# Gram products head by head, a new order of the fill, and a new order and split at the end of stage one

## What was changed

The Gram product of the batches from 3 on runs all four row tiles of one head before the next head, and waits for the second addition only ahead of the third head. The first Gram product is no longer split around the key sums and has fewer fillers ahead of it; VectorE's order in the fill is another. The value product puts the constant row behind three tiles in batch 0, behind one in the last batch, and behind two else. At the end of stage one the weight matrices of batch 6 are made ahead of the last scores, the transposes of batch 7 come behind the value product of batch 6, the last additions alternate with maxima, and three pieces of w1 instead of two are rounded by ScalarE and VectorE.

```diff
@@ -113,6 +113,7 @@
         ones = cut(P)
         w_stage = flat[:, 2 * CH * CW:]
         w_rounded = w_stage.bitcast(I16)
+        CAST = 3
         w2f = w2q[:, :].bitcast(F32)
         Tn_sb = w2f[:, 0:1024].rearrange("p (j e) -> p j e", e=P)
         W2o = w2f[:, 1024:2048].rearrange("p (j e) -> p j e", e=P)
@@ -361,10 +362,10 @@
 
             def load_w2(q):
 
-                if q < PIECES - 2:
+                if q < PIECES - CAST:
                     sp.wait_ge(w1q_done, q + 1)
                 else:
-                    sp.wait_ge(w1v_done, q - PIECES + 3)
+                    sp.wait_ge(w1v_done, q - PIECES + CAST + 1)
                 sp.dma_start(w_stage[:, bass.ds(q * PW, PW)].rearrange("p (k n) -> p k n", n=D),
                              w2_v[q]).then_inc(w2_in[2 * q // PIECES], 16)
 
@@ -603,7 +604,7 @@
                         shift_w1(q)
                         integer_w1(q)
                     rstd_out(b)
-                    for q in range(4, PIECES - 2):
+                    for q in range(4, PIECES - CAST):
                         shift_w1(q)
                         integer_w1(q)
                 if b == B:
@@ -769,17 +770,15 @@
                 if b == B - 3:
                     key_copy(B - 1)
                 squares(b, range(NT))
-            weights_out(B - 2, range(1))
             left_rows(B - 1)
-            weights_out(B - 2, range(1, 2))
+            weights_out(B - 2)
             local_out(B - 2)
             exponentials(B - 1)
-            round_w1(PIECES - 2)
-            round_w1(PIECES - 1)
-            squares(B - 2, range(1))
+            for q in range(PIECES - CAST, PIECES):
+                round_w1(q)
             weights_out(B - 1)
             local_out(B - 1)
-            squares(B - 2, range(1, NT))
+            squares(B - 2, range(NT))
             squares(B - 1, range(NT))
             nc.scalar.preload_act_table(ACT.Gelu)
             act.wait_ge(t_done, B)
@@ -944,7 +943,7 @@
 
             def integers_w1(q):
 
-                dve.wait_ge(w1a_step, q - PIECES + 3)
+                dve.wait_ge(w1a_step, q - PIECES + CAST + 1)
                 V.tensor_copy(w1q[:, q * PW:q * PW + PW], w_rounded[:, 2 * q * PW:2 * q * PW + PW]).then_inc(w1v_done, 1)
 
             def w1_scale():
@@ -1014,21 +1013,21 @@
             normalise(0, range(2, NT))
             statistics(1)
             dve.wait_ge(blocks_in, 32)
+            columns(0)
             key_rows(0)
-            columns(0)
             products(0)
-            normalise(1, range(2, 3))
             scores(0)
-            normalise(1, range(3, NT))
+            normalise(1, range(2, NT))
             half_weighted(0)
+            tile_statistics(2, range(1))
             half_weighted(1)
             columns(1)
             key_rows(1)
             products(1)
-            tile_statistics(2, range(1))
+            tile_statistics(2, range(1, 2))
             value_weights(0)
             scores(1)
-            tile_statistics(2, range(1, NT))
+            tile_statistics(2, range(2, NT))
             joined_statistics(2)
             add_product(0, range(NT - 1))
             reciprocals(1)
@@ -1051,29 +1050,30 @@
             columns(B - 1)
             products(B - 1)
             w1_scale()
-            largest_of_tiles(B - 3, range(1))
+            value_weights(B - 2)
             scores(B - 1)
-            value_weights(B - 2)
             constant_row(B - 2)
-            largest_of_tiles(B - 3, range(1, 2))
+            largest_of_tiles(B - 3, range(2))
             reciprocals(B - 1)
             largest_of_tiles(B - 3, range(2, NT))
-            integers_w1(PIECES - 2)
-            add_product(B - 2, range(NT - 1))
-            largest_of_tiles(B - 2, range(1))
-            integers_w1(PIECES - 1)
-            add_product(B - 2, range(NT - 1, NT))
+            add_product(B - 2, range(NT))
+            for q in range(PIECES - CAST, PIECES):
+                integers_w1(q)
             value_weights(B - 1)
             constant_row(B - 1)
-            largest_of_tiles(B - 2, range(1, NT))
-            add_product(B - 1, range(2))
+            largest_of_tiles(B - 2, range(2))
+            add_product(B - 1, range(1))
+            largest_of_tiles(B - 2, range(2, 3))
+            add_product(B - 1, range(1, 2))
+            largest_of_tiles(B - 2, range(3, NT))
+            add_product(B - 1, range(2, 3))
+            largest_of_tiles(B - 1, range(1))
+            add_product(B - 1, range(3, NT))
             dve.wait_ge(ve_done, B - 1)
             V.reciprocal(recs[:, 0:T - 4], ve2[:, 0:T - 4]).then_inc(early_step, 1)
-            add_product(B - 1, range(2, NT))
-            largest_of_tiles(B - 1, range(2))
+            largest_of_tiles(B - 1, range(1, 3))
             dve.wait_ge(sq_done, T)
             V.tensor_scalar(ve2[:, T - 4:T], ssq[:, T - 4:T], 1.0 / D, EPS, ALU.mult, ALU.add).then_inc(last_ve, 1)
-            largest_of_tiles(B - 1, range(2, 3))
             dve.wait_ge(last_ve, 1)
             V.reciprocal(recs[:, T - 4:T], ve2[:, T - 4:T]).then_inc(xs_step, 2)
             largest_of_tiles(B - 1, range(NT - 1, NT))
@@ -1379,28 +1379,36 @@
 
                 return nc.tensor.transpose(spread(bank), column.to_broadcast([P, P]), ident[:, :])
 
-            def gram(b, tiles=range(NT)):
+            def gram(b):
+
+                def block(i, h):
+                    first = h % 2 * P
+                    return nc.tensor.matmul(PS[:, h // 2, h % 2 * (P + 1):h % 2 * (P + 1) + P + 1], q_sb[b % 2][:, i, h, :],
+                                            k_sb[b % 2][:, i, h // 2, first:first + P + 1],
+                                            start=(i == 0 and (b > 2 or h % 2 == 0)), stop=(i == NT - 1),
+                                            skip_group_check=True)
 
                 pe.wait_ge(k_in[b % 2], key_loads(b))
-                wait(pe, x2_done, 4 * (b - 2) + 2)
                 wait(pe, gw_done, 2 * b)
-                for i in tiles:
-                    if b > 2:
-                        pe.wait_ge(q_done, scalar_rows(b - 1) + i + 1)
-                    elif i < 2:
-                        pe.wait_ge(q_done, 2 * b + i + 1)
-                    elif b == 2:
-                        pe.wait_ge(qp_done, i - 1)
-                    else:
-                        pe.wait_ge(qv_done, 2 * b + i - 1)
+                if b > 2:
+                    pe.wait_ge(q_done, scalar_rows(b))
                     for h in range(NH):
-                        first = h % 2 * P
-                        mm = nc.tensor.matmul(PS[:, h // 2, h % 2 * (P + 1):h % 2 * (P + 1) + P + 1], q_sb[b % 2][:, i, h, :],
-                                              k_sb[b % 2][:, i, h // 2, first:first + P + 1],
-                                              start=(i == 0 and h % 2 == 0), stop=(i == NT - 1),
-                                              skip_group_check=True)
-                if NT - 1 in tiles:
-                    mm.then_inc(g_done, 1)
+                        if h % 2 == 0:
+                            pe.wait_ge(x2_done, 4 * (b - 2) + h // 2 + 1)
+                        for i in range(NT):
+                            mm = block(i, h)
+                else:
+                    wait(pe, x2_done, 4 * (b - 2) + 2)
+                    for i in range(NT):
+                        if i < 2:
+                            pe.wait_ge(q_done, 2 * b + i + 1)
+                        elif b == 2:
+                            pe.wait_ge(qp_done, i - 1)
+                        else:
+                            pe.wait_ge(qv_done, 2 * b + i - 1)
+                        for h in range(NH):
+                            mm = block(i, h)
+                mm.then_inc(g_done, 1)
 
             def key_sums(b):
 
@@ -1459,8 +1467,9 @@
                                               skip_group_check=True)
                     return mm
 
-                tile(0, True)
-                tile(1, True)
+                lead = 3 if b == 0 else 1 if b == B - 1 else 2
+                for i in range(lead):
+                    tile(i, True)
                 if 0 < b < B - 2:
                     rank_terms(b + 1)
                 pe.wait_ge(row_done, b + 1)
@@ -1468,13 +1477,12 @@
                     pe.wait_ge(w1_step, 4 * NH + 2)
                 for i in range(NT):
                     mm = nc.tensor.matmul(PS[:, OUT_BANK[i], :], first_row[32 * i:32 * i + 32, :],
-                                          c_sb[32 * i:32 * i + 32, :], start=(i >= 2), stop=(i < 2), skip_group_check=True)
-                    if i < 2:
+                                          c_sb[32 * i:32 * i + 32, :], start=(i >= lead), stop=(i < lead),
+                                          skip_group_check=True)
+                    if i < lead:
                         mm.then_inc(o_done, 1)
-                tile(2, False).then_inc(o_done, 1)
-                if b == B - 2:
-                    turn_weights(B - 1)
```

(16 more changed lines are left out.)

## What the kernel has to compute

```python
def _channel_attention(qm, km, vm, scale):      # over features, not rows
    scores = jnp.einsum('bhdn,bhen->bhde', qh, kh) * scale
    attn = jax.nn.softmax(scores, axis=-1)
    out = jnp.einsum('bhde,bhen->bhdn', attn, vh)
...
att = attention(q*wqg+bqg, k*wkg+bkg, v*wvg+bvg) + attention(q*wql+bql, k*wkl+bkl, v*wvl+bvl)
x = x + tanh(g_xattn[0]) * (2.0 * att * wp + bp)          # q = layernorm(x), k = v = ctx
...
def _qlinear(x2d, w, b):                        # integers of max |x| / 127
    xq, sx = _quant_per_tensor(x2d); wq, sw = _quant_per_tensor(w)
    return (jnp.matmul(xq, wq.T) + b[None, :]) * (sw * sx)
x = x + tanh(g_ffn[0]) * _qlinear(gelu(_qlinear(layernorm(x), w1, b1)), w2, b2)
```

## Where the time went without the edit

| | |
|---|---|
| time, median of 3 runs | 363.75 us (362.92 to 363.86) |
| the profiled execution's own time | 364.23 us |
| span of its profile | 361.4 us |
| TensorE (PE) busy | 347.0 us (96%) |
| VectorE (DVE) busy | 317.5 us (88%) |
| ScalarE (ACT) busy | 288.8 us (80%) |
| GpSimd (POOL) busy | 153.5 us (42%) |
| granted TensorE clock, mean | 0.995 of full speed |

### Profiler output for the unedited kernel

How to read it: one execution, slowest core, us unless ns; L and a number is a source line. 1 busy time by engine, 2 the same in 40 slices (tenths; PEclk the granted TensorE clock), 3 DMA queues, 4 the chain that set the end, 5 groups by cost and what they waited for, 6 DMA issues and landing times.

```text
span 361.4 us, 6527 instructions
## 1 busy us (share of the span) xinstructions
PE 347.0 (96%) x2344; PEld 236.7 (66%) x2344; DVE 317.5 (88%) x608; ACT 288.8 (80%) x497; POOL 153.5 (42%) x175
## 2 busy tenths in 40 slices
PE   8998999999998989999999999999999999999995
PEld 2576887887876775554444444444548888888884
DVE  3588998998999788999996967988779999999995
ACT  1566889889898855879788989898799999999520
POOL 2656697697799970069637347440000000000000
PEclk9899999999999999999999999999999999999999
DMA  7999999664311453857779992300383999995126
GB/s 223 371 390 405 405 349 333 226 233 149 117 46 73 144 207 132 334 239 326 293 290 358 344 414 64 116 0 2 122 373 113 344 421 424 424 421 233 70 116 233
DMA packets 25986, 89.22 MB, mean 247 GB/s; under 512 B 2465, under 2 KB 14241, under 8 KB 17506
## 3 DMA queue, kind: packets, MB, share of 16 engines
q1 hardware_dynamic: 25296, 88.35, 63.7%
q10 hardware_dynamic: 658, 0.46, 0.4%
HBM read 57.35 MB, written 31.46 MB: 246 GB/s over the span
## 4 chain that ended last, share of the span: by engine, by line
PE 71%; DVE 15%; ACT 8%; issue 4%; POOL 1%; DVEq 0%; ACTq 0%; POOLq 0%
PE PS L1648 20%; PE PS L1603 15%; PE PS L1398 8%; PE PS L1457 7%; DVE hmax L1169 6%; ACT ring L825 5%; PE PS L1601 4%; PE PS L1443 4%; PE PS L1376 3%; PE PS L1470 3%; DVE hmax L960 2%; PE PS L1409 2%; PE PS L1432 2%; DVE ring L1138 2%; PE PS L1421 2%
## 5 line engine op out<-in xcount | busy, mean ns | idle before, releaser
L805 ACT ACTIVATE ring<-PS,bias,sc 128x512 f32<-128x512 f32 x128 | 98.8, 779 | 16.9 <-PE PS L1601 4.5
L1169 DVE TENSOR_REDUCE hmax<-ring 128x1 f32<-128x2048 f32 x30 | 66.5, 2270 | 2.7 <-ACT ring L805 2.7
L825 ACT ACTIVATE ring<-ring,sc 128x2048 int16<-128x2048 f32 x29 | 55.6, 1986 | 0.0
L1603 PE MATMUL PS<-mid,w1q 128*128 128x512 bf16 x256 | 55.4, 379 | 0.0
L1601 PE MATMUL PS<-mid,w1q 128*128 128x512 bf16 x244 | 53.7, 379 | 0.5 <-DVE mid L1156 0.5
L1603 PEld LDWEIGHTS PS<-mid,w1q 128*128 128x128 bf16 x256 | 25.0, 98 | 30.2
L1601 PEld LDWEIGHTS PS<-mid,w1q 128*128 128x128 bf16 x244 | 23.6, 98 | 28.8 <-ACT ring L805 0.9
L1648 PE MATMUL PS<-w2q,ring 128*128 128x256 f16 x336 | 39.0, 273 | 0.0
L1648 PEld LDWEIGHTS PS<-w2q,ring 128*128 128x128 f16 x336 | 32.9, 98 | 4.0
L1299 DVE SCALAR_TENSOR_TENSOR X<-PS,sc,X 128x512 f32<-128x512 f32 x48 | 35.3, 747 | 0.0
L1457 PEld LDWEIGHTS PS<-w2q,ring 128*128 128x128 f32 x256 | 29.9, 192 | 7.2 <-issue 7.2
(11 more groups left out here) (158 smaller groups left out, 636.0 us busy)
## 6 DMA issues: line engine op xcount, KB each, us to landing
spilled_hidden<-ring SPq DMA_DIRECT2D x20, 1024.0 KB, 4.4
ring<-spilled_hidden SPq DMA_DIRECT2D x20, 1024.0 KB, 9.0
ring<-in_ctxT SPq DMA_DIRECT2D x8, 1024.0 KB, 5.7
ring<-in_ctx SPq DMA_DIRECT2D x8, 896.0 KB, 7.1
X<-in_x SPq DMA_DIRECT2D x7, 1024.0 KB, 8.9
out<-X SPq DMA_DIRECT2D x7, 1024.0 KB, 9.6
ring<-in_w1T SPq DMA_DIRECT2D x4, 1024.0 KB, 11.6
ring<-in_w2T SPq DMA_DIRECT2D x8, 512.0 KB, 4.1
```

The costliest lines, as they stand in the source:

```text
L805: nc.scalar.activation(ring[:, s * CH + c, (h % CH) * N:(h % CH + 1) * N], PS[:, hidden_bank(s, h), :], ACT.Gelu, scale=SC1, bias=bias1[:, ...
L825: nc.scalar.activation(ring16[:, s * CH + c, 0:CW], ring[:, s * CH + c, :], ACT.Copy, scale=ISH).then_inc(hy_done, n)
L1169: V.tensor_reduce(hmax[:, bass.ds(CH * g + c, 1)], ring[:, s * CH + c, :], AX.X, ALU.max, apply_absolute_value=True).then_inc(hm_done, 1)
L1603: mm = nc.tensor.matmul(hidden.rearrange("p (i t w) -> p i t w", i=NT, t=NT), w, turned_block(g, k), start=(k == 0), stop=(k == NH - 1))
```

## Timing with the edit

Faster: a run takes 0.91% less time than it did.

| | before | after | ratio, 95% interval |
|---|---|---|---|
| median, first comparison | 363.81 us (4 runs) | 360.54 us (4 runs) | 0.9909 [0.9888, 0.9930] |
| median, side by side with two of the experiments | 363.49 us (14 runs) | 360.81 us (5 runs) | 0.9928 [0.9904, 0.9951] |
| span of the profile | 361.4 us | 358.7 us | |
| TensorE busy | 347.0 us (96%) | 345.3 us (96%) | |
| VectorE busy | 317.5 us (88%) | 318.9 us (89%) | |

The kernel is faster by 2.7 to 3.3 us. The busy times hardly differ: waits went, not work. Three marks of the two traces cut the way into stage two into three parts; all numbers are differences of start times in microseconds.

A forecast was written before the change was run, and what follows sets the result against it. TensorE was taken to bound stage one nearly everywhere and stage two: 363.75 - 1.2 (steady loop) - 1.0 (fill) - 0.9 (end of stage one) = 360.65 us. Predicted 360.7 us, range 359.2 to 362.5 us, chance of faster 0.83.

The forecast's parts named there:

- steady loop: Stage one's iterations: head by head, the Gram product drops its 0.29 us wait in four iterations, about 1.2 us won.
- fill: Start of stage one: one tile of statistics fewer ahead of the third Gram product, 0.77 us wait filled; 1.0 us won.
- end of stage one: Batch 6's value product no longer waits 1.00 us for weight products; ScalarE's squares sooner, third rounding about 1.1 us; 0.9 won.
- Stage two keeps what is won: Stage two, after stage one: bound by TensorE, so all that is won ahead of it stays.
- The other side: Rival: ScalarE's later last squares and first Gram product at half clock lose 2 us against 0.5 won, 365.2 us; slower 0.07.

## Review

### Why the prediction was right in sum and not in its steps

The prediction said 363.75 - 1.2 (steady loop) - 1.0 (fill) - 0.9 (end of stage one) = 360.65 us. Measured were 360.54 against 363.81 us and, in a second comparison, 360.81 against 363.49. The main cause is that waits in stage one went, in three places of similar size: by the rows of the two traces 0.55 us in the fill, 0.82 us in the steady loop and 0.95 us at the end, 2.32 us in all, and TensorE in stage two hands it on unchanged (its last addition starts 2.33 us sooner). The rows show 2.32 us won where the prediction counted 3.1, so that its time is met so closely by the first comparison (3.27 us) is in part luck. Putting the Gram product's old order back alone cost 0.99 us of the steady stretch, putting the last scores first again alone cost 1.11 us of the end.

**Stage two keeps what is won: right.** From VectorE's first quantisation with the new scale to the last addition it is 219.2 us in both traces.

**Steady loop, 1.2 us: the mechanism was right, the size wasn't.** Head by head the Gram product should no longer wait for the second of two additions. The wait of 0.29 us ahead of each Gram product is gone, and with the order row by row and the wait for both additions put back it returned (0.33 us, released by VectorE's addition). The step that failed is "VectorE and ScalarE still idle about 1 us in each iteration and should keep up". ScalarE's idle 0.92 us wasn't slack: it is a wait inside a ring, since its squares wait for VectorE's fourth addition, which stood behind reciprocals, which wait for ScalarE's exponentials. That ring takes 13.68 us; TensorE alone goes round in 13.43, as the first iteration shows. Where the reciprocals were moved behind the fourth addition, TensorE's new wait of 0.26 us for the weights vanished, but an iteration still took 13.62 us, because the weights' transposes then waited for GpSimd, which waits for the reciprocals. So the three middle iterations won 0.20 us each (13.68 instead of 13.88), not 0.29; the first, which the ring doesn't hold yet, won 0.45; and the last, which had no such wait to lose, paid 0.25 for the new one. Their sum, 0.82 us, is close to four times 0.20 by chance.

**Fill, 1.0 us: too high.** Right was that the first columns, VectorE's step on the first Gram product's sums, can't come before about 17 us (16.77) and that nearly all of the 2.45 us won there is given back by batch 1's columns (0.11 left). The term was one tile of statistics fewer ahead of the third Gram product and a wait of 0.77 us filled. The statistics came 0.83 us sooner, but the sum left out that GpSimd takes batch 0's constant row first and reaches them 0.3 us late, and a wait of 0.59 us for normalised rows stands ahead of the Gram product where the 0.77 was filled; 0.55 us was left, between traces that both had half clock in this stretch. Between traces at full clock it was 0.2 to 0.6 us, so the term remains the least certain one.

**End of stage one, 0.9 us: right in sum (0.95), by a wrong account.** Making batch 6's weights ahead of the last scores was counted as the source and is a necessary part, but alone, in the kernel before, it made the kernel slower (365.44 us against 363.49): in its trace VectorE's last addition of batch 6 stood behind casts, TensorE idled 2.43 us, and the clock halved. With the old order of the last additions and maxima alone put back, the end took 0.49 us longer. The third piece of rounding was booked as ScalarE's cost "in return", and there the sign was wrong: with two pieces the end took 0.59 us longer (361.52 us against 360.81), because GpSimd's sixth piece then runs beside VectorE's small operation behind the last square, which took 0.96 us instead of 0.16. ScalarE paid nothing for the third piece, since it waits for batch 7's transposes anyway; VectorE paid 0.28 us. The losses of the three undone alone (1.11, 0.49, 0.59) sum to more than the 0.95 won in all; the parts need each other and can't be added.

**The other side (fewer fillers leave the first Gram product at half clock, and later last squares): in part real.** In the changed kernel's first trace the first Gram product did start at half clock and took 4.5 us instead of 3.8, but VectorE was still busy with batch 1's statistics until 16.87, so it cost nothing. In one other execution with the same fill, in which rows of batch 0 came 1.2 us late, it did cost: TensorE idled, the product took 6.12 us, VectorE waited 1.07 us for it, and batch 2's Gram product came 2.0 us later than in that trace, the late rows included. An execution of the old fill with rows about as late kept full clock and reached that point 1.35 us sooner. How often the new fill meets this isn't known. The last squares came sooner and not later: the last one starts 24.74 us behind the last Gram product instead of 25.38.

What stays open is the size of the fill's part, which parts of the new order at the end would be enough, and why the first comparison of times shows 3.3 us where the rows show 2.3; the second, 2.7 us, agrees with them within its interval.

### What to carry to other kernels

An engine that idles a little in each round of a loop has slack only if what it waits for doesn't in turn wait for it: follow the wait round before you say that it keeps up. When an operation is moved forward in one engine's list, look at what every list behind it must hand over next; a reorder that is good as a set can lose as a single part. And ask of each small operation on the last chain whether VectorE and GpSimd will be at work at the same time there.

### What the runs showed of the hardware that wasn't expected

A VectorE operation on 128x4 numbers took 0.96 us instead of 0.16 while GpSimd's 128x1024 operation ran, and both ended within 0.03 us of each other (132.01 and 131.98). GpSimd's took its usual 1.04 us, so this looks like a wait and not like a shared rate. The profile books it as VectorE's busy time, so no list of waits shows it. The Trainium skill, "SBUF — State Buffer", section "SBUF: two separate sides", says that the port pair that these two engines share is an exclusive lock, held for a whole instruction, while the other blocks; for VectorE it names operations in a two-port mode or with two inputs in SBUF. The trace agrees with the block here (0.80 us more); in which mode this operation ran no run shows. By that page, as an estimate, such a collision can cost up to GpSimd's whole operation, 1.04 us here. In the changed kernel VectorE's third cast took 1.26 us instead of 0.41 to 0.44 beside a GpSimd operation that took 1.54 us instead of 1.12. Not every VectorE operation is held: a reciprocal of 128x28 took 0.32 us in the kernel before, beside a GpSimd operation, and 0.32 in the changed one, with GpSimd idle.

The granted clock of the first 14 us isn't the same in each execution of the same instructions: in two profiles of the changed kernel it was 0.50 and 1.00 between 10 and 12 us, and batch 2's Gram product started at 36.16 and 35.32. Behind the same wait of 1.18 us near the end of stage one it stayed at 1.00 in both traces of the changed kernel and fell to 0.50 in one with two pieces; behind the wait of 2.43 us it fell to 0.50 too.
